# Expert blocks of 128 rows in place of 256, in a routed feed-forward layer

**Profiler page.** One profiled execution on the slowest core, in us unless ns is written; L12 is line 12 of the kernel. 1 busy time (PEld: TensorE's weight loads), 2 busy tenths in 40 slices (PEclk: granted clock), 3 DMA queues, 4 the chain that ended last, 5 costly groups with the idle time before them and its releaser, 6 DMA issues.

```text
span 681.4 us, 10501 instructions
## 1 busy us (share of the span) xinstructions
PE 532.3 (78%) x3618; PEld 385.1 (57%) x3618; DVE 391.6 (57%) x1073; ACT 226.0 (33%) x407; POOL 223.3 (33%) x263
## 2 busy tenths in 40 slices
PE   4168874678778999999999850278178999999997
PEld 2034542544467899999998840258143444455576
DVE  5937886578777343445775385755774332233356
ACT  0035562135322333333333330042055444333311
POOL 3599966047500771015734177140000000000000
PEclk9569997579966999999999975586579999999999
DMA  7960000001192887677876122000000000000011
GB/s 209 259 186 1 2 1 1 0 28 56 50 383 69 260 264 239 196 226 237 269 234 202 46 52 54 16 0 1 0 1 0 1 0 0 1 16 15 16 31 48
DMA packets 60808, 62.59 MB, mean 92 GB/s; under 512 B 6242, under 2 KB 52322, under 8 KB 60514
## 3 DMA queue, kind: packets, MB, share of 16 engines
q1 hardware_dynamic: 56674, 53.71, 26.1%
q0 software_dynamic: 4096, 8.40, 4.1%
HBM read 43.74 MB, written 18.35 MB: 91 GB/s over the span
## 4 chain that ended last, share of the span: by engine, by line
PE 60%; DVE 18%; POOL 11%; issue 3%; ACT 3%; DMA 3%; SPq 1%; DVEq 0%; ACTq 0%; POOLq 0%
PE bank L899 11%; PE big L889 10%; PE big L872 8%; PE bank L1064 8%; PE low L1084 4%; POOL area_k L450 2%; POOL area_z L415 2%; POOL w_down L406 2%; PE bank L842 2%; POOL x L424 1%; PE low L879 1%; PE low L1049 1%; PE bank L770 1%; DVE inv L1231 1%; PE bank L774 1%
## 5 line engine op out<-in xcount | busy, mean ns | idle before, releaser
L1274 DVE SCALAR_TENSOR_TENSOR area_h<-area_h,big 128x1024 f32<-128x1024 f32 x46 | 56.1, 1220 | 72.6 <-ACT area_h L572 72.0
L899 PE MATMUL bank<-area_w,area_h 128*128 128x128 f32 x736 | 91.6, 278 | 1.8 <-DVE area_h L1274 1.8
L450 POOL DMA_INDIRECT area_k<-slots_out,pos x64 | 60.8, 950 | 90.0 <-DMA slots_out<-area_w 66.6
L889 PE MATMUL big<-area_w 128*128 128x256 f32 x368 | 90.1, 390 | 0.0
L899 PEld LDWEIGHTS bank<-area_w,area_h 128*128 128x128 f32 x736 | 87.5, 195 | 2.3 <-DVE area_h L1274 1.2
L431 POOL DMA_INDIRECT slots_in<-area_z,pos x64 | 61.5, 961 | 81.7 <-DVE pos L1340 62.8
L572 ACT ACTIVATE area_h<-big 128x1024 f32<-128x1024 f32 x46 | 47.1, 1024 | 116.7 <-PE big L889 116.7
L889 PEld LDWEIGHTS big<-area_w 128*128 128x128 f32 x368 | 68.8, 197 | 8.0
L1064 PE MATMUL bank<-area_h,w_down 128*128 128x512 f32 x128 | 58.0, 596 | 0.0
L563 ACT ACTIVATE area_h<-big 128x512 f32<-128x512 f32 x64 | 38.2, 597 | 49.7 <-PE big L872 49.7
L1226 DVE TENSOR_REDUCE neg_max<-low 128x16 bf16<-128x1024 f32 x32 | 39.1, 1220 | 14.6 <-PE low L727 14.6
(11 more groups left out here) (206 smaller groups left out, 927.1 us busy)
## 6 DMA issues: line engine op xcount, KB each, us to landing
area_w<-in_w SPq DMA_DIRECT2D x46, 512.0 KB, 3.8
slots_in<-zero_e SPq DMA_DIRECT2D x2, 2944.0 KB, 17.4
area_w<-slots_in SPq DMA_DIRECT2D x46, 128.0 KB, 3.7
slots_out<-area_w SPq DMA_DIRECT2D x46, 128.0 KB, 3.5
x<-in_x SPq DMA_DIRECT2D x8, 256.0 KB, 5.0
w_up<-in_w_up SPq DMA_DIRECT2D x1, 2048.0 KB, 11.1
w_down<-in_w_down SPq DMA_DIRECT2D x1, 2048.0 KB, 13.5
out<-x SPq DMA_DIRECT2D x16, 128.0 KB, 1.8
```

Of the source, the lines that this page charges most:

```text
L450: pool.indirect_dma_start(out=yg[:, m % RING, :], out_offset=None, in_=slots_out[g], in_offset=bass.IndirectOffsetOnAxis(ap=pos[:, k, t:t ...
L889: ins = mm(big[u][:, f * SW:(f + 1) * SW], wb[:, r, f * P:(f + 1) * P], xt[:, u, :], start=True, stop=True)
L899: ins = mm(bank[2 + u][:, t * D:(t + 1) * D], hid0[:, u, f, t * P:(t + 1) * P], wb[:, r, F + f * D:F + (f + 1) * D], start=(f == 0), stop= ...
L1274: dve.scalar_tensor_tensor(hid0[:, u, :, :], hid0[:, u, :, :], 1.0, big[u][:, :].rearrange("p (f n) -> p f n", f=FC), ALU.add, ALU.mult).t ...
```

**Old kernel.**

| | before |
|---|---|
| median of 3 runs | 684.86 us (684.11 to 688.05) |
| the profiled execution | 683.24 us |
| its span | 681.4 us |
| TensorE busy | 532.3 us (78%) |
| VectorE busy | 391.6 us (57%) |
| ScalarE busy | 226.0 us (33%) |
| GpSimd busy | 223.3 us (33%) |
| bytes moved by DMA | 62.59 MB |
| chain that ended last, shares | PE 60%, DVE 18%, POOL 11% |

**Computes.**

```python
def _L0_ffn_ref(x, Wg, W1, W2):
    h = x.reshape(-1, d)
    logits = h @ Wg.T
    scores, idx = jax.lax.top_k(logits, 2)
    scores = jax.nn.softmax(scores.astype(jnp.float32), axis=-1).astype(x.dtype)
    up = jnp.einsum('nd,edf->enf', h, W1)
    act = jax.nn.silu(up)
    out = jnp.einsum('enf,efd->ned', act, W2)
    sel = jnp.take_along_axis(out, idx[:, :, None], axis=1)
    y = jnp.sum(scores[:, :, None] * sel, axis=1)
    return y.reshape(b, t, d)
...
x = x + jnp.tanh(g_xattn[0]) * _L0_xattn_ref(_layernorm(x, axis=-1), ...)
x = x + jnp.tanh(g_ffn[0]) * _L0_ffn_ref(_layernorm(x, axis=-1), L0_ffn_Wg, L0_ffn_W1, L0_ffn_W2)
```

**Patch.** Blocks have 128 rows. There are 39 per group, 78 in all, in place of 23 and 46, so 9,984 rows pass through the blocks in place of 11,776, and the expert weights are loaded 78 times in place of 46. A block's up product has four matmuls of 128 columns in place of 256, its down product four matmuls in place of eight, its transposes are one in place of two, and its rows are 64 KB each way in place of 128 KB. The ring keeps four places. The first group's 16 tiles are combined after blocks 45 to 69 of 78 (two of every three) in place of one or two after each block from 27 of 46.

```diff
-SW = 256
+SW = 128
 NBS = tuple(2 * n * P // SW + E - 1 for n in GT)
...
-        x_row = area_w[:, 4096:5120].rearrange("p (r t d) -> p r t d", r=DEEP, d=D)
-        y_row = area_w[:, 5120:6144].rearrange("p (r t d) -> p r t d", r=DEEP, d=D)
-        xt = area_w[:, 6144:6656].rearrange("p (u n) -> p u n", u=2)
+        x_row = area_w[:, 4096:4096 + DEEP * SW].rearrange("p (r t d) -> p r t d", r=DEEP, d=D)
+        y_row = area_w[:, 5120:5120 + DEEP * SW].rearrange("p (r t d) -> p r t d", r=DEEP, d=D)
+        xt = area_w[:, 6144:6144 + 2 * SW].rearrange("p (u n) -> p u n", u=2)
...
-        zt_c = area_h[:, 2 * FC * SW:2 * FC * SW + 2 * CW].rearrange("p (u n) -> p u n", u=2)
+        zt_c = area_h[:, 2048:2048 + 2 * CW].rearrange("p (u n) -> p u n", u=2)
...
-                act.activation(hid0[:, u, :, :], big[u][:, :].rearrange("p (f n) -> p f n", f=FC), ACT.Tanh, scale=0.5)\
+                act.activation(hid0[:, u, :, :], big[u][:, 0:FC * SW].rearrange("p (f n) -> p f n", f=FC), ACT.Tanh, scale=0.5)\
                     .then_inc(s["b_tanh"], 1)
...
-                dve.scalar_tensor_tensor(hid0[:, u, :, :], hid0[:, u, :, :], 1.0, big[u][:, :].rearrange("p (f n) -> p f n", f=FC),
+                dve.scalar_tensor_tensor(hid0[:, u, :, :], hid0[:, u, :, :], 1.0, big[u][:, 0:FC * SW].rearrange("p (f n) -> p f n", f=FC),
                                          ALU.add, ALU.mult).then_inc(s["b_act"], 1)
...
                 y_out(n, n % DEEP, first=n < DEEP)
-                if n > NBS[0] + 3 and t < GT[0]:
-                    for _ in range(1 + n % 2):
-                        if t < GT[0]:
-                            combine(t)
-                            t += 1
+                if n > NBS[0] + 5 and n % 3 > 0 and t < GT[0]:
+                    combine(t)
+                    t += 1
```

**Outcome.** The edit cost 8.8% of the run time.

| | before | after |
|---|---|---|
| median | 685.07 us | 746.95 us (744.71 to 748.87, 4 runs) |
| ratio to before | 1 | 1.0883 (95% interval 1.0856 to 1.0911) |
| span of the profiled execution | 681.4 us | 742.6 us |
| TensorE busy, whole span | 532.3 us | 533.6 us |
| bytes moved by DMA | 62.59 MB | 76.62 MB |

The kernel is 61.9 us slower. Nearly all of it comes from the expert stage. The last down products start at 386.2 us before and at 446.7 us after, 60.5 us apart; from there to the end of the span it is 295 us before and 296 us after.

A forecast was written before the change was run, and what follows sets the result against it. The prediction took row-load latency through the four-place ring to bound the expert stage: 78 x 2.7 = 211 us in place of about 172, 39 us more. 685 + 39 = 724 us, range 704 to 755 for 8 times in 10.

The forecast's parts named there:

- the mechanism: Expert stage: with four places and smaller blocks, transfer latency sets a 2.7 us period, TensorE waits for rows; 39 us more.
- which loop bounds: Expert-stage ring: freed place to landed rows, 4.2 us, plus transpose and down product, 1.2 us, make two periods at least 5.4 us.
- neither TensorE's work nor the DMA engines set the pace: Expert stage: TensorE's work alone gives 146 us, DMA engines alone 167 us; transfer latency was expected to give 211 us.
- TensorE's work does not halve with the block: Expert stage: the prediction halved TensorE's work per block to about 1.87 us, 146 us for 78 blocks.
- the landing time was taken over unchanged: Expert-stage row loads: landing put at 3.5 us after issue, as in the kernel before, though smaller loads may land somewhat sooner.
- transpose and down product: End of the expert-stage loop: half of 0.38 and of 1.95 us, about 1.2 us in two periods.
- later landing by bunched transfers: Expert-stage loads: a risk that transfers that bunch land later, named without a size.
- a lower clock: TensorE in the expert stage: a risk that idling gets it a clock below the granted 1.00, named without a size.
- The other side: Expert stage: loads land sooner, DMA engines alone take 2.14 us per block, 167 us; kernel about 680 us; faster by over 0.5%: 0.10.

**Why the prediction was right, and where its sum was short.**

The forecast was 724 us in a range of 704 to 755; the kernel took 746.95 us, against 685.07 us before. The loss was forecast as 39 us and came out as 61.9 us: the mechanism was right, and one of its terms was too small.

**The main cause is the ring of four places: a block's loads have two block times to land in, the change halved the block time, and TensorE now waits for rows.** With 128-row blocks and a ring of eight the kernel took 693.29 us, 53.7 of the 61.9 us lost, with the same bytes, the same 78 blocks and the same order of the combine. TensorE's waits for row loads were 1.0 us in the stage before, 59.6 us after, and 9.8 us with eight places.

**A step that held: which loop bounds.** The prediction had two periods made of the time from a freed place to the landing of the rows, and one transpose and one down product behind it. The trace after shows that loop piece by piece in the chain that ended last. Issuing the rows ahead of the weights, the same bytes in another order, gave 20.9 us back, which a limit by bytes alone does not explain.

**A step that held: neither TensorE's work nor the DMA engines set the pace.** TensorE was idle for 60 of the 224 us of the stage. The DMA engines stood at a share of 0.75 over the stage, and reached 0.97 once they had eight places to fill.

**A step that failed and hardly moved the sum: TensorE's work does not halve with the block.** The prediction halved it to 1.87 us per block, 146 us in all. TensorE was busy for 164 us of the stage, against 161 us before, although 15% fewer rows pass through the blocks; and with eight places a block still took it some 2.02 us in a stretch without a wait. So dropping the padding saved it less time than halving gives.

**The step that was short: the landing time was taken over unchanged.** "It lands 3.5 us after its issue" was a figure of the kernel before, from a stretch of 40 us; over its whole stage the median was 3.7 us. In the changed kernel rows land after 4.0 us, in that stretch and over the stage. One turn is then:

| term of two periods | predicted | measured, one turn |
|---|---|---|
| end of down product to issue of the rows | 0.71 us | 0.70 us (301.26 to 301.96) |
| issue to landing, and the start of the transpose | 3.5 us | 4.06 us (301.96 to 306.02) |
| transpose and down product | 1.2 us | 1.34 us (306.02 to 307.36) |
| sum | 5.4 us | 6.10 us |

The 0.5 us of the landing alone, per two periods, are 0.25 x 78 = 20 us of the 23 us by which the sum was short, an estimate from the medians of that stretch; over the whole stage the rise is 0.3 us. The transpose and down product took 0.14 us longer than the 1.2 us put in for them. Over the whole stage the period was 2.97 us, 76 down products in 226 us, in place of 2.7, as some turns are shorter than the one shown. The prediction had named later landing by bunched transfers as a risk, and kept it out of the likeliest case.

Why rows of half the size land later is not shown. The DMA share over the stage hardly moved (0.74 before, 0.75 after), so it is not the share alone. Between kernels with 128-row blocks later landing goes with a higher share. The stores of 64 KB show it, as four of these kernels make the same ones (share over the stage as the sum of the queues' shares; "half of the weights" leaves out the load of the down matrix once the ring has been filled):

| kernel | DMA share | median us to landing, store of 64 KB |
|---|---|---|
| ring of four, half of the weights | 0.57 | 2.3 |
| ring of eight, half of the weights | 0.67 | 2.9 |
| the changed kernel | 0.75 | 3.7 |
| ring of eight, all weights | 0.93 | 4.1 |

The kernels with half of the weights also have fewer bytes of the same block queued ahead of a store; but within each pair, with the same bytes ahead, the store landed later at the higher share (2.3 and 2.9 us, 3.7 and 4.1 us).

The Trainium skill, "DMA: Bandwidth & Descriptors", section "Anatomy of one DMA — SWDGE (gpsimd) path", gives for one transfer of GpSimd's path a fixed cost of about 2.0 us plus its bytes at 436 GB/s. An estimate from that page of the Trainium skill is 2.15 us for 64 KB. These stores are SyncE's; the 2.3 us at the lowest share are close to the estimate, the 3.7 us of the changed kernel are not, and there the measurement decides.

**A risk that did not come: a lower clock.** The prediction named that an idling TensorE may be granted a lower clock. Over the stage the granted clock was 0.99, close to the 2.4 GHz level, with TensorE busy for 164 of 224 us.

**The other side, that the DMA engines alone set the pace, at 2.14 us per block and 680 us,** needed loads that land sooner. They landed later. With a ring of eight the kernel came near to that side, at 693.29 us, since there the landing time hardly counts. It did not get below the kernel before. The prediction had no term for the time that SyncE needs to issue a block: with eight places SyncE no longer waited for a place and issued a block every 2.31 us, and 78 blocks at that pace are 180 us, more than the 172 us of the 46 blocks before. Leaving out half of the weight bytes as well gave only 3.4 us more, at 2.29 us per block. With four places the same half gave 32.1 us (714.81 us): there fewer bytes also let the rows land sooner (after 2.56 us in one turn on the chain).

**What to carry to other kernels.**

A ring that is deep enough for one tile size is not for half of it: count the time from the end of the work that frees a place to the start of the work that needs the load, in tile times, and set it against issue delay plus landing. Halving a tile calls for about twice the places if the same latency is to stay hidden; the bytes that the smaller tiles load again cost little here once the places were there. Allow for later landing than in the kernel before: rows took 4.0 us here in place of 3.5 to 3.7. And set the new tile time against what the issuing engine needs per tile, 2.3 us here: it is the next limit behind the ring.

**What the runs showed of the hardware.**

- A smaller transfer can land later: over the stage 64 KB of rows took 4.0 us at a DMA share of 0.75, where 128 KB had taken 3.7 us at 0.74.
- With each block's row load issued ahead of its weights, a row load still took between 3.6 and 4.5 us in the turns on the chain: I had expected 3.5 us. It shares the DMA engines with the loads and stores of other blocks.
- SyncE, with no place to wait for, needed 2.05 us to issue the three transfers of a block and read the expert's number where the issues are written out one by one, 1.20 us of them in the three issues (0.34 + 0.43 + 0.43), and 2.3 us where they run in a loop.
